# A running-sum kernel on eight cores: the copy of the last column moves from GpSimd to ScalarE, and two low parts of weights move to VectorE

## The chip, the cores and the metric

The kernel runs on the 8 cores of one Trainium2 chip. Each core works on one of the 8 sequences of the batch, with all weights, and no core talks to another. The metric is the device time of the slowest core in microseconds (us). Before the change three runs gave 331.32, 331.57 and 331.69 us; the median is 331.57 us.

## The reference, cut to what matters

Per sequence there are T = 2048 tokens of C = 512 channels. `xn` is the normalised input, H = 16 heads have D = 32 channels each.

```python
xn = (x - mean(x)) / sqrt(var(x) + 1e-5)
# attention with running sums
q, k, v = split(xn @ Wqkv.T + bqkv)
q = elu(q * scale) + 1;  k = elu(k * scale) + 1
k_cumsum  = cumsum(k, axis=time)
kv_cumsum = cumsum(k * v, axis=time)
denom = clip(sum_over_head(q * k_cumsum), 1e-3, None)
attn  = (q * kv_cumsum / denom) @ Wproj.T + bproj
# channel mixing
xr = mu_r * xn + (1 - mu_r) * xn_prev          # xn_prev: one token earlier
xk = mu_k * xn + (1 - mu_k) * xn_prev
ffn = sigmoid(xr @ W_r.T) * (relu(xk @ W_k.T) ** 2 @ W_v.T)
out = x + attn + ffn
```

## The kernel before, in words

**Tiling.** Channels lie on the 128 partitions in CB = 4 blocks, tokens along the free side. The 2048 tokens are done in 4 groups (g = 0 to 3) of G = 512. Each group runs the same 28 jobs on TensorE, in the order of the list `JOBS`: job n is one block e of 128 output channels of one matrix. Job 0 is k of block 0, then v0, q0, k1, v1, q1, the four f (the reference's W_k) as jobs 6 to 9, k2 to q3 as jobs 10 to 15, then r0 (16), w0 (17), r1 (18), w1 (19), r2 (20), w2 (21), r3 (22), w3 (23), and the four projections p as jobs 24 to 27.

**Three passes.** Every operand is split into a high part, rounded to the fast matmul type, and a low part, the rest: `lo = whole - hi`. A product is three matmuls of 512 tokens: high by high, high weight by low operand, low weight by high operand. With four input blocks a job is 12 matmuls. ScalarE makes the high parts (`w_high(n)`, `xk_high`, `xr_high`, `ka_high`, `y_high`), GpSimd most of the low parts (`w_low(n)`, `xk_low`, `xr_low`, `ka_low`, `y_low`). The low parts of the 28 weight blocks are made once, in group 0, between the other work: those of the list `W_LO_POOL` on GpSimd, the rest on VectorE. A tensor named `pair` holds xk or xr or xn, by place; `w_lo<-w_raw,w_hi` in a row is one `w_low(n)`, `ka_lo` is `ka_low`, `y_lo<-y_raw` is `y_low`.

**Running sums.** For each block e, VectorE makes k (`k_whole`, line 764), the product with v (line 770) and then two scans over the 512 tokens, of k and of kv (`running_sums`, line 775), into `y_raw`. The scan starts from `carry[:, e]`, the last column of the same block's sums in the group before. GpSimd's `times_q(g, e)` first waits for both scans, copies their last columns (128 partitions x 2 numbers) into `carry` (line 316), and then, after VectorE's q (`q_whole`, line 782), multiplies both sums in place by q (lines 319 and 320). The copy must come first, as the product overwrites the column; hence the wait for `carry_done`. VectorE's `divide(g, e)` follows, then the high and low part of y.

**What sets the order.** Each engine has one instruction list, written out by hand: group 0 in full, groups 1 to 3 by a loop. An engine takes its list strictly in order, and a wait for a semaphore holds up all that stands behind it. PSUM has 8 banks; the jobs take 7 of them in turn, so job n needs the bank of job n-7 read out (job 7 needs the bank of k0, read by the first scan). `weights_ready(n)` makes TensorE wait in group 0 for the low part of the weights of job n; the parts of one engine are counted, so job 17 waits for the GpSimd count that `w_low(17)` completes, and job 22 for the VectorE count that `w_low(22)` completes.

Of the kernel before, what the change touches and what calls it, by code (L numbers as in the profile page):

```python
# [8 lines left out]
ACT = mybir.ActivationFunctionType  # L9
# [10 lines left out]
G = 512  # L20
CB = 4
# [18 lines left out]

W_BATCHES = [(0, 1), (1, 2), (2, 3), (3, 4), (4, 8), (8, 12), (12, 16), (16, 22), (22, 28)]

W_LO_POOL = [0, 1, 2, 3, 4, 5, 8, 9, 10, 11, 12, 13, 14, 15, 16, 17, 19, 21, 23, 25, 27]
W_LO_DVE = [n for n in range(NJ) if n not in W_LO_POOL]

VEC_Q, VEC_K, VEC_V, VEC_MU_R, VEC_MU_K, VEC_PROJ = range(6)
# [2 lines left out]
def program(nc, x_tok, x_t, weights, vectors, out_t):  # L49
# [15 lines left out]
    with ExitStack() as ctx:  # L65
        def sb(name, shape, dt=F32):
            return ctx.enter_context(nc.sbuf_tensor(name, shape, dt))
# [21 lines left out]
        y_raw, y_hi_lo = low_part("y", [P, 2, CB, G])  # L89
# [13 lines left out]
        carry = sb("carry", [P, CB, 2])  # L103
# [32 lines left out]
        k_act, k_done, kv_done, kcs_done, kvcs_done = sem("k_act"), sem("k_done"), sem("kv_done"), sem("kcs_done"), sem("kvcs_done")  # L136
# [132 lines left out]
        def _(pool):  # L269
# [3 lines left out]
            def w_low(n):  # L273
                pool.wait_ge(w_hi_ready, n + 1)
                minus_hi(w_lo[:, n], w_raw[:, n], w_hi[:, n]).then_inc(w_lo_pool, 1)
# [35 lines left out]
            def times_q(g, e):  # L311

                i = CB * g + e
                pool.wait_ge(kcs_done, i + 1)
                pool.wait_ge(kvcs_done, i + 1)
                pool.tensor_copy(carry[:, e].unsqueeze(2), y_raw[:, :, e, G - 1:G]).then_inc(carry_done, 1)  # L316
                pool.wait_ge(q_done, i + 1)
                pool.wait_ge(carry_done, i + 1)
                pool.tensor_tensor(kk(e), kk(e), qq[:], ALU.mult).then_inc(qk_done, 1)  # L319
                pool.tensor_tensor(kv(e), kv(e), qq[:], ALU.mult).then_inc(num_done, 1)  # L320
# [26 lines left out]
                w_low(n)  # L347
            for c in range(CB):
                xk_low(0, c)
            w_low(8)  # L350
            w_low(9)
            times_q(0, 0)
            w_low(10)
            w_low(11)
# [75 lines left out]
        def _(act):  # L430
            def w_high(n):
                first, end = W_BATCHES[w_batch(n)]
                if n == first:
                    act.wait_ge(w_loaded[w_batch(n)], 16)
                act.activation(w_hi[:, n], w_raw[:, n], ACT.Copy).then_inc(w_hi_ready, 1)  # L435
# [4 lines left out]
            def mean_row(g):  # L440

                act.wait_ge(rows_loaded, 16 * g)
                act.wait_ge(xr_done, CB * g)
                act.activation(spare, rows[:, 0], ACT.Copy).then_inc(mean_spare, 1)
# [33 lines left out]
            def xr_high(g, c):  # L478
                hi, lo, raw = k_pair(g)
                act.wait_ge(xr_done, CB * g + c + 1)  # L480
                round_hi(hi[:, c], raw[:, c]).then_inc(xr_hi_done, 1)
# [12 lines left out]
            def tile_copy(t):  # L494
                act.wait_ge(xs_lo_done, t + 1)
                act.activation(tile_of(xn[:, :, PAD:PAD + G], t), x_T(t), ACT.Copy).then_inc(xn_done, 1)

            def half_relu(g, e):

                ex_free(act, g, "f", e)  # L500
                act.wait_ge(mm["f"], CB * g + e + 1)
                act.activation(ex_of("f", e), bank(g, "f", e), ACT.Relu, scale=0.5).then_inc(relu_done, 1)
# [14 lines left out]
            def k_feature(g, e):  # L517
                exp_relu(g, "k", e, k_exp, k_act)

            def v_evict(g, e):  # L520
                if e == 0 and g > 0:
                    act.wait_ge(mm["p"], CB * g)
                act.wait_ge(mm["v"], CB * g + e + 1)
                act.activation(kv(e), bank(g, "v", e), ACT.Identity, bias=vec(VEC_V, e)).then_inc(v_act, 1)

            def q_feature(g, e):
                exp_relu(g, "q", e, q_exp, q_act)

            def y_high(g, e):
                act.wait_ge(y_done, CB * g + e + 1)  # L530
                round_hi(y_hi_lo[:, 0, e], kv(e)).then_inc(y_hi_done, 1)
# [34 lines left out]
            k_feature(0, 1)  # L566
            w_high(12)
            w_high(13)
            v_evict(0, 1)
            w_high(14)  # L570
            w_high(15)
            q_feature(0, 1)
            w_high(16)
            w_high(17)
            half_relu(0, 0)
            w_high(18)
            ka_high(0, 0)
# [20 lines left out]
            w_high(22)  # L598
            w_high(23)
            k_feature(0, 3)  # L600
            v_evict(0, 3)
            w_high(24)
            w_high(25)
# [4 lines left out]
            tanh(0, 0)  # L608
            y_high(0, 1)
            mean_row(1)  # L610
            y_high(0, 2)
            tanh(0, 1)
            rstd_row(1)
# [11 lines left out]
            for g in range(1, GROUPS):  # L625
                k_feature(g, 0)
                v_evict(g, 0)
                q_feature(g, 0)
                k_feature(g, 1)
                v_evict(g, 1)  # L630
                q_feature(g, 1)
                half_relu(g, 0)
                half_relu(g, 1)
                ka_high(g, 0)
                y_high(g, 0)
                half_relu(g, 2)
                ka_high(g, 1)
                xr_before(g, 0)
                y_high(g, 1)
                half_relu(g, 3)  # L640
                ka_high(g, 2)
                ka_high(g, 3)
                xr_before(g, 1)
                xr_high(g, 0)
                k_feature(g, 2)
                xr_before(g, 2)
                xr_high(g, 1)
                v_evict(g, 2)
                xr_before(g, 3)
                xr_high(g, 2)  # L650
                q_feature(g, 2)
                xr_high(g, 3)
                k_feature(g, 3)
                v_evict(g, 3)
                q_feature(g, 3)
                y_high(g, 2)
                if g < LAST:
                    mean_row(g + 1)
                tanh(g, 0)
                if g < LAST:  # L660
                    rstd_row(g + 1)
                y_high(g, 3)
                if g < LAST:
                    xk_before(g + 1, 0)
                tanh(g, 1)
                for c in range(1, CB):
                    if g < LAST:
                        xk_before(g + 1, c)
                        xk_high(g + 1, c - 1)
                if g < LAST:  # L670
                    xk_high(g + 1, CB - 1)
                tanh(g, 2)
                tanh(g, 3)
                if g < LAST:
                    for c in range(CB):
                        xs_high(g + 1, c)

        @block.vector
        def _(dve):
# [70 lines left out]
            def w_low(n):  # L750
                dve.wait_ge(w_hi_ready, n + 1)
                dve.tensor_tensor(w_lo[:, n], w_raw[:, n], w_hi[:, n].bitcast(F32), ALU.subtract).then_inc(w_lo_dve, 1)  # L752
# [8 lines left out]
            def k_whole(g, e):  # L761

                dve.wait_ge(k_act, CB * g + e + 1)
                dve.scalar_tensor_tensor(bank(g, "k", e), ex_of("k", e), 1.0, bank(g, "k", e), ALU.min, ALU.add).then_inc(k_done, 1)  # L764
# [67 lines left out]
                token_shift(0, c, xk_prev, VEC_MU_K, xk_done)  # L832
            w_low(6)
            w_low(7)
            k_whole(0, 0)
            running_sums(0, 0)
            q_whole(0, 0)
# [247 lines left out]
```

## Time and profile before

| what | value |
|---|---|
| median of three runs | 331.57 us (331.32 to 331.69) |
| span of the profiled execution, slowest core (core 0) | 322.8 us |
| spans of the eight cores | 321.6 to 322.8 us |
| TensorE busy | 313.0 us |
| VectorE busy | 210.0 us |
| GpSimd busy | 199.3 us |
| ScalarE busy | 162.6 us |
| granted TensorE clock | full in all 40 slices |

The span is the time from a core's first to its last instruction in the one execution that was profiled. The device time of that execution is not on the page by itself; the median of the runs shown stands 8.8 us above the span (331.57 - 322.8), which is start and end around the program. The busy times say which engine is full on average; which wait counts is read from the order in time.

### The profile page before, as it was taken

What the parts mean: (1) busy time and instruction counts of PE and PEld (TensorE: products, weight loads), DVE (VectorE), ACT (ScalarE), POOL (GpSimd) and SP (SyncE); (2) the same over time, 40 slices, a digit from 0 to 9 for tenths busy, and PEclk for the clock granted to TensorE, in tenths of its full rate; (3) what the DMA queues carried; (4) which work ended last, traced back from release to release, by engine and by line L of the source; (5) the groups of instructions that cost most, each with busy time, mean ns of one, the idle gap of its engine ahead of it and who ended that gap; (6) DMA issues with size and microseconds to landing.
All of it is one profiled execution on the core that took longest, in us unless ns stands there. A gap on an engine that the chain in (4) does not pass through costs nothing.

```text
span 322.8 us, 3972 instructions; the slowest of 8 cores (321.6 to 322.8 us)
## 1 busy us (share of the span) xinstructions
PE 313.0 (97%) x1413; PEld 259.5 (80%) x1413; DVE 210.0 (65%) x308; ACT 162.6 (50%) x264; POOL 199.3 (62%) x182
## 2 busy tenths in 40 slices
PE   4799999999999999999999999999999999999996
PEld 3698888787888888888888888888888888888885
DVE  4775888999736876786424695789521586765113
ACT  3589979812824359526504437833902437842000
POOL 4459899999993188545850358745790328746410
PEclk9999999999999999999999999999999999999999
DMA  7999203240025032040025015040013100000002
GB/s 194 278 320 307 76 3 130 67 130 2 0 97 164 0 130 66 2 131 0 7 94 161 0 23 174 1 132 1 1 65 118 79 0 3 0 0 0 2 32 97
DMA packets 11475, 24.92 MB, mean 77 GB/s; under 512 B 1216, under 2 KB 1472, under 8 KB 10944
## 3 DMA queue, kind: packets, MB, share of 16 engines
q1 hardware_dynamic: 11456, 24.67, 24.1%
q8 instruction: 11, 0.18, 0.2%
q14 instruction: 8, 0.07, 0.1%
HBM read 20.46 MB, written 4.21 MB: 76 GB/s over the span
## 4 chain that ended last, share of the span: by engine, by line
PE 78%; DVE 9%; ACT 9%; issue 2%; DMA 1%; POOL 0%; ACTq 0%; DVEq 0%
PE psum L969 25%; PE psum L970 25%; PE psum L968 25%; ACT w_hi L435 2%; DVE w_lo L752 1%; ACT pair_hi L438 1%; PE psum L976 1%; ACT ex L513 1%; DMA res<-x_tok 1%; ACT psum L515 1%; DVE y_raw L775 1%; DVE xn L732 1%; DVE y_raw L793 1%; DVE y_raw L796 1%; ACT psum L463 1%
## 5 line engine op out<-in xcount | busy, mean ns | idle before, releaser
L968 PE MATMUL psum<-pair_hi,w_hi 128*128 128x512 f32 x304 | 118.5, 390 | 0.1
L969 PE MATMUL psum<-pair_lo,w_hi 128*128 128x512 f32 x304 | 118.4, 390 | 0.0
L970 PE MATMUL psum<-pair_hi,w_lo 128*128 128x512 f32 x304 | 118.4, 389 | 0.0
L968 PEld LDWEIGHTS psum<-pair_hi,w_hi 128*128 128x128 f32 x304 | 57.1, 188 | 12.6 <-issue 0.5
L969 PEld LDWEIGHTS psum<-pair_lo,w_hi 128*128 128x128 f32 x304 | 57.1, 188 | 11.9
L970 PEld LDWEIGHTS psum<-pair_hi,w_lo 128*128 128x128 f32 x304 | 57.1, 188 | 11.7
L513 ACT ACTIVATE ex<-psum,vecs 128x512 f32<-128x512 f32 x32 | 24.8, 774 | 51.7 <-PE psum L970 51.7
L271 POOL TENSOR_TENSOR pair_lo<-pair_raw,pair_hi 128x512 fp32r<-128x512 f32 x32 | 41.6, 1317 | 10.1 <-ACT pair_hi L438 9.8
L775 DVE TENSOR_TENSOR_SCAN y_raw<-ones,carry,psum 128x512 f32<-128x512 f32 x32 | 39.2, 1268 | 0.6
L319 POOL TENSOR_TENSOR y_raw<-y_raw,qq 128x512 f32<-128x512 f32 x16 | 20.7, 1295 | 20.6 <-DVE qq L782 19.7
L316 POOL COPY carry<-y_raw 128x2 f32<-128x2 f32 x16 | 3.5, 217 | 46.7 <-DVE y_raw L775 46.7
L748 DVE SCALAR_TENSOR_TENSOR pair_raw<-xn,vecs,psum 128x512 f32<-128x512 f32 x32 | 23.6, 744 | 12.0 <-ACT psum L463 9.6
L271 POOL TENSOR_TENSOR w_lo<-w_raw,w_hi 128x512 fp32r<-128x512 f32 x21 | 29.0, 1389 | 2.3 <-ACT w_hi L435 2.3
L807 DVE SCALAR_TENSOR_TENSOR res<-psum,vecs,res 128x512 f32<-128x512 f32 x15 | 11.2, 750 | 27.0 <-PE psum L970 21.9
L329 POOL TENSOR_TENSOR res<-res,ex 128x512 f32<-128x512 f32 x16 | 20.6, 1291 | 12.6 <-DVE ex L802 12.6
L764 DVE SCALAR_TENSOR_TENSOR psum<-ex,psum 128x512 f32<-128x512 f32 x16 | 11.1, 695 | 25.3 <-ACT psum L515 25.3
L271 POOL TENSOR_TENSOR y_lo<-y_raw,y_lo 128x512 fp32r<-128x512 f32 x16 | 23.0, 1436 | 6.3 <-ACT y_lo L438 6.3
L968 PE MATMUL psum<-ka_hi,w_hi 128*128 128x512 f32 x64 | 25.0, 391 | 0.7 <-issue 0.7
L970 PE MATMUL psum<-ka_hi,w_lo 128*128 128x512 f32 x64 | 24.9, 390 | 0.0
L969 PE MATMUL psum<-ka_lo,w_hi 128*128 128x512 f32 x64 | 24.9, 389 | 0.0
L515 ACT ACTIVATE psum<-psum,vecs 128x512 f32<-128x512 f32 x32 | 24.0, 751 | 1.1
L970 PE MATMUL psum<-y_lo,w_lo 128*128 128x512 f32 x60 | 23.4, 389 | 0.0
(78 smaller groups left out, 489.6 us busy)
## 6 DMA issues: line engine op xcount, KB each, us to landing
res<-x_tok SPq DMA_DIRECT2D x16, 256.0 KB, 4.6
res<-x_t SPq DMA_DIRECT2D x4, 1024.0 KB, 6.0
out_t<-res SPq DMA_DIRECT2D x15, 256.0 KB, 2.0
w_raw<-weights SPq DMA_DIRECT2D x3, 1024.0 KB, 13.7
w_raw<-weights SPq DMA_DIRECT2D x2, 1536.0 KB, 22.1
xn<-x_t SPq DMA_DIRECT2D x6, 512.0 KB, 5.5
rows<-stat_rows SPq DMA_DIRECT2D x3, 512.0 KB, 4.9
w_raw<-weights SPq DMA_DIRECT2D x4, 256.0 KB, 5.8
```

Of the source, the lines that this page charges most:

```text
L271: return pool.tensor_tensor(lo, whole, hi.bitcast(F32), ALU.subtract)
L319: pool.tensor_tensor(kk(e), kk(e), qq[:], ALU.mult).then_inc(qk_done, 1)
L329: pool.tensor_tensor(res[:, e], res[:, e], ex_of("r", e), ALU.add).then_inc(sum_done, 1)
L513: act.activation(ex_of(m, e), bank(g, m, e), ACT.Exp, bias=vec(kind, e), scale=scale_b).then_inc(exp_done, 1)
L515: act.activation(bank(g, m, e), bank(g, m, e), ACT.Relu, bias=vec(kind, e), scale=scale_b).then_inc(done, 1)
L748: dve.scalar_tensor_tensor(whole, body(c), vec(kind, c), shift_bank(g, kind, c), ALU.mult, ALU.add).then_inc(done, 1)
L764: dve.scalar_tensor_tensor(bank(g, "k", e), ex_of("k", e), 1.0, bank(g, "k", e), ALU.min, ALU.add).then_inc(k_done, 1)
L775: dve.tensor_tensor_scan(sums, ones[:].broadcast_to([P, G]), bank(g, m, e), carry[:, e, kind:kind + 1], ALU.mult, ALU.add).then_inc(done, 1)
L807: dve.scalar_tensor_tensor(res[:, e], bank(g, "p", e), vec(VEC_PROJ, e), res[:, e], ALU.add, ALU.add).then_inc(res_done, 1)
L968: pe.matmul(to, w_hi[:, n, c], hi[:, c], start=(c == 0), stop=False)
L969: pe.matmul(to, w_hi[:, n, c], lo[:, c], start=False, stop=False)
L970: return pe.matmul(to, w_lo[:, n, c], hi[:, c], start=False, stop=(c == CB - 1))
```

## The change

Four things are edited.

1. `times_q` on GpSimd loses its copy into `carry` and the two waits ahead of it. It still waits for `carry_done`.
2. ScalarE gets a function `keep_carry(g, e)` that waits for the two scans and makes the same copy. It is called four times in each group, at places written into ScalarE's list.
3. `w_low(8)` and `w_low(9)` leave GpSimd's list, where they stood between the last `xk_low` and the first `times_q`.
4. They enter VectorE's list behind `w_low(7)`, ahead of the first `k_whole`.

```diff
-W_LO_POOL = [0, 1, 2, 3, 4, 5, 8, 9, 10, 11, 12, 13, 14, 15, 16, 17, 19, 21, 23, 25, 27]
+W_LO_POOL = [0, 1, 2, 3, 4, 5, 10, 11, 12, 13, 14, 15, 16, 17, 19, 21, 23, 25, 27]
...
             def times_q(g, e):
                 i = CB * g + e
-                pool.wait_ge(kcs_done, i + 1)
-                pool.wait_ge(kvcs_done, i + 1)
-                pool.tensor_copy(carry[:, e].unsqueeze(2), y_raw[:, :, e, G - 1:G]).then_inc(carry_done, 1)
                 pool.wait_ge(q_done, i + 1)
                 pool.wait_ge(carry_done, i + 1)
...
+            def keep_carry(g, e):
+                act.wait_ge(kcs_done, CB * g + e + 1)
+                act.wait_ge(kvcs_done, CB * g + e + 1)
+                act.activation(carry[:, e].unsqueeze(2), y_raw[:, :, e, G - 1:G], ACT.Copy).then_inc(carry_done, 1)
...
# group 0, ScalarE: keep_carry(0, 0) behind w_high(13), keep_carry(0, 1) behind w_high(17),
# keep_carry(0, 2) behind k_feature(0, 3), keep_carry(0, 3) behind mean_row(1)
# groups 1 to 3, ScalarE: behind q_feature(g, 0), q_feature(g, 1), xr_high(g, 3), y_high(g, 2)
...
# VectorE
             w_low(6)
             w_low(7)
+            w_low(8)
+            w_low(9)
             k_whole(0, 0)
```

GpSimd's list in group 0, from the four low parts of xk to the second pair of products by q, before. Each row names the semaphores it waits for; `qq` is q, `carry` the last columns.

```order
L271 TENSOR_TENSOR pair_lo<-pair_raw,pair_hi 128x512 [waits xk_hi_done] x4
L271 TENSOR_TENSOR w_lo<-w_raw,w_hi 128x512 [waits w_hi_ready] x2
L316 COPY carry<-y_raw 128x2 [waits kvcs_done,kcs_done]
L319 TENSOR_TENSOR y_raw<-y_raw,qq 128x512 [waits carry_done,q_done]
L320 TENSOR_TENSOR y_raw<-y_raw,qq 128x512
L271 TENSOR_TENSOR w_lo<-w_raw,w_hi 128x512 [waits w_hi_ready] x2
L316 COPY carry<-y_raw 128x2 [waits kvcs_done,kcs_done]
```

The same place after the change:

```order
L271 TENSOR_TENSOR pair_lo<-pair_raw,pair_hi 128x512 [waits xk_hi_done] x4
L316 TENSOR_TENSOR y_raw<-y_raw,qq 128x512 [waits carry_done,q_done]
L317 TENSOR_TENSOR y_raw<-y_raw,qq 128x512
L271 TENSOR_TENSOR w_lo<-w_raw,w_hi 128x512 [waits w_hi_ready] x2
L316 TENSOR_TENSOR y_raw<-y_raw,qq 128x512 [waits carry_done,q_done]
```

Two low parts and both copies are gone, and the first product, now on line 316, follows the low parts of xk directly. Its wait for `carry_done` is now answered by ScalarE.

ScalarE's list in group 0 around the first copy, from the second k (`ex` is its exponential) to the second q, before:

```order
L513 ACTIVATE ex<-psum,vecs 128x512 [waits k_mm]
L515 ACTIVATE psum<-psum,vecs 128x512 [waits k_exp]
L435 ACTIVATE w_hi<-w_raw 128x512 [waits w_loaded6]
L435 ACTIVATE w_hi<-w_raw 128x512
L524 ACTIVATE y_raw<-psum,vecs 128x512 [waits v_mm]
L435 ACTIVATE w_hi<-w_raw 128x512 x2
```

The same place after the change:

```order
L513 ACTIVATE ex<-psum,vecs 128x512 [waits k_mm]
L515 ACTIVATE psum<-psum,vecs 128x512 [waits k_exp]
L430 ACTIVATE w_hi<-w_raw 128x512 [waits w_loaded6]
L430 ACTIVATE w_hi<-w_raw 128x512
L496 ACTIVATE carry<-y_raw 128x2 [waits kvcs_done,kcs_done]
L524 ACTIVATE y_raw<-psum,vecs 128x512 [waits v_mm]
```

The copy stands behind the high parts of weights 12 and 13 and ahead of v of block 1; all that follows on ScalarE, the second v first, comes after it. On VectorE a row of two `w_lo` ahead of the first k becomes a row of four.

## Rows read from the trace of the kernel before

Times are microseconds from the start of core 0's span. Shapes are partitions x elements. `xN` is the number of instructions merged in a row; a row's length runs from the first start to the last end.

**Rows 1.** The page's first part: busy time, share, instructions.
```profile
PE 313.0 (97%) x1413; PEld 259.5 (80%) x1413; DVE 210.0 (65%) x308; ACT 162.6 (50%) x264; POOL 199.3 (62%) x182
```

**Rows 2.** Busy time in two stretches: start:end, length, engines, clock, DMA.
```profile
24.60:59.60 35.00, 35.00 (x156) 28.88 (x155) 28.26 (x42) 32.63 (x56) 33.49 (x29) 1.00 0.35 116
78.00:146.00 68.00, 68.00 (x301) 56.31 (x300) 49.56 (x76) 36.18 (x58) 44.57 (x39) 1.00 0.22 70
```

**Rows 3.** TensorE in order of time: start, length, what, [idle before].
```profile
59.79 0.40 PE L970 MATMUL psum<-pair_hi,w_lo 128*128 128x512 f32 x1
60.94 0.47 PE L968 MATMUL psum<-ka_hi,w_hi 128*128 128x512 f32 x1 [0.75 <-issue]
...
74.41 0.39 PE L970 MATMUL psum<-ka_hi,w_lo 128*128 128x512 f32 x1
74.94 0.47 PE L968 MATMUL psum<-pair_hi,w_hi 128*128 128x512 f32 x1
```

**Rows 4.** GpSimd in order of time, 29 to 76 us.
```profile
29.43 2.54 POOL L271 TENSOR_TENSOR w_lo<-w_raw,w_hi 128x512 fp32r<-128x512 f32 x2
33.01 0.19 POOL L316 COPY carry<-y_raw 128x2 f32<-128x2 f32 x1 [1.03 <-DVE y_raw L775]
33.52 1.29 POOL L319 TENSOR_TENSOR y_raw<-y_raw,qq 128x512 f32<-128x512 f32 x1 [0.33 <-DVE qq L782]
...
38.51 0.21 POOL L316 COPY carry<-y_raw 128x2 f32<-128x2 f32 x1
38.86 1.30 POOL L319 TENSOR_TENSOR y_raw<-y_raw,qq 128x512 f32<-128x512 f32 x1
...
59.07 1.76 POOL L271 TENSOR_TENSOR w_lo<-w_raw,w_hi 128x512 fp32r<-128x512 f32 x1
60.78 0.65 POOL L316 COPY carry<-y_raw 128x2 f32<-128x2 f32 x1
61.57 1.30 POOL L319 TENSOR_TENSOR y_raw<-y_raw,qq 128x512 f32<-128x512 f32 x1
...
68.40 0.19 POOL L316 COPY carry<-y_raw 128x2 f32<-128x2 f32 x1
68.73 1.29 POOL L319 TENSOR_TENSOR y_raw<-y_raw,qq 128x512 f32<-128x512 f32 x1
...
72.95 1.30 POOL L271 TENSOR_TENSOR y_lo<-y_raw,y_lo 128x512 fp32r<-128x512 f32 x1
```

**Rows 5.** ScalarE in order of time, 25 to 39 us.
```profile
25.73 0.62 ACT L435 ACTIVATE w_hi<-w_raw 128x512 fp32r<-128x512 f32 x1
...
32.83 1.14 ACT L435 ACTIVATE w_hi<-w_raw 128x512 fp32r<-128x512 f32 x2
33.87 0.68 ACT L524 ACTIVATE y_raw<-psum,vecs 128x512 f32<-128x512 f32 x1
...
38.01 0.59 ACT L502 ACTIVATE ex<-psum 128x512 f32<-128x512 f32 x1
```

**Rows 6.** VectorE in order of time, 23 to 75 us.
```profile
23.42 0.69 DVE L752 TENSOR_TENSOR w_lo<-w_raw,w_hi 128x512 fp32r<-128x512 f32 x1
24.30 1.51 DVE L752 TENSOR_TENSOR w_lo<-w_raw,w_hi 128x512 fp32r<-128x512 f32 x1 [0.20 <-ACT w_hi L435]
28.88 0.70 DVE L764 SCALAR_TENSOR_TENSOR psum<-ex,psum 128x512 f32<-128x512 f32 x1 [3.06 <-ACT psum L515]
...
30.41 2.45 DVE L775 TENSOR_TENSOR_SCAN y_raw<-ones,carry,psum 128x512 f32<-128x512 f32 x2
...
59.63 1.75 DVE L752 TENSOR_TENSOR w_lo<-w_raw,w_hi 128x512 fp32r<-128x512 f32 x1
...
73.58 1.21 DVE L752 TENSOR_TENSOR w_lo<-w_raw,w_hi 128x512 fp32r<-128x512 f32 x1
```

**Rows 7.** Group 1: the last low part of xr, and TensorE after it.
```profile
131.58 1.29 POOL L271 TENSOR_TENSOR pair_lo<-pair_raw,pair_hi 128x512 fp32r<-128x512 f32 x1 [2.10 <-ACT pair_hi L438]
...
137.62 0.39 PE L968 MATMUL psum<-ka_hi,w_hi 128*128 128x512 f32 x1
```

More of the change, by code:

```diff
@@ L349, in _ @@
                 xk_low(0, c)
-            w_low(8)
-            w_low(9)
             times_q(0, 0)
@@ L568, in _ @@
             w_high(13)
+            keep_carry(0, 0)
             v_evict(0, 1)
@@ L574, in _ @@
             w_high(17)
+            keep_carry(0, 1)
             half_relu(0, 0)
@@ L600, in _ @@
             k_feature(0, 3)
+            keep_carry(0, 2)
             v_evict(0, 3)
@@ L610, in _ @@
             mean_row(1)
+            keep_carry(0, 3)
             y_high(0, 2)
@@ L628, in _ @@
                 q_feature(g, 0)
+                keep_carry(g, 0)
                 k_feature(g, 1)
@@ L631, in _ @@
                 q_feature(g, 1)
+                keep_carry(g, 1)
                 half_relu(g, 0)
@@ L652, in _ @@
                 xr_high(g, 3)
+                keep_carry(g, 2)
                 k_feature(g, 3)
@@ L656, in _ @@
                 y_high(g, 2)
+                keep_carry(g, 3)
                 if g < LAST:
```

## The prediction

> **What bounds the kernel now.** I read four views. First the page's busy times: TensorE is busy 313.0 us of a span of 322.8, no other engine over 210 [rows 1]. So TensorE sets the end, and an edit of the other engines counts only where TensorE waits. Second, busy time by stretch: from 78 us on TensorE is busy 68.00 us of 68.00 [rows 2], at 0.226 us a pass (68.00 / 301). Third, TensorE in order of time, for its holes. Behind the first 24.6 us, in which this change moves nothing, there are two. The last pass of job 16 starts at 59.79 and job 17 at 60.94, 1.15 us later where 0.23 is normal: 0.92 lost. Job 21's last pass starts at 74.41, job 22 at 74.94: 0.30 lost [rows 3]. Together 1.22 us; that is all the change can win there.
>
> Fourth, who ends these holes. Job 17 needs `w_low(17)`, GpSimd's at 59.07 + 1.76 = 60.83 [rows 4], 0.11 ahead of the job. Job 22 needs `w_low(22)`, VectorE's at 73.58 + 1.21 = 74.79 [rows 6], 0.15 ahead. GpSimd is the one behind the first: of the 35.00 us from 24.60 it is busy 33.49, so idle 1.51 [rows 2], and 1.03 + 0.33 of that lies just before 33.52 [rows 4]. From 33.52 to 60.83 it runs without a break worth naming. What decides is when this run starts, and what is in it.
>
> **The two low parts that move.** On GpSimd `w_low(8)` and `w_low(9)` take 2.54 us, from 29.43 to 31.97, and then GpSimd sits idle 1.03 us until the first sums are done [rows 4]. They stand ahead of the run, not in it: taking them off GpSimd moves the run by nothing, it only waits longer. On VectorE they fill an idle stretch. It ends `w_low(7)` at 25.81 and waits 3.06 us for the first k at 28.88 [rows 6]. The high part of weight 9 is there at 26.35 (25.73 + 0.62) [rows 5]. One low part costs VectorE 0.69 us while GpSimd is idle (23.42), 1.51 where GpSimd's low parts of xk run beside it (24.30), and 1.75 at worst (59.63) [rows 6]. Two then cost from 1.38 to 3.50 us. I take the row nearest in time and in what runs beside it, 1.51 each: 3.02, so they end at 28.83, just in time for 28.88; at 1.75 the first k is 0.43 late. The sums of block 0 end at 32.86 (30.41 + 2.45) [rows 6] and ScalarE's copy can't start before 33.87 (below), so 0.43 is covered. Job 7, which needs the first scan's bank (30.41 plus half of 2.45, so 31.7), starts at 24.60 + 36 passes x 0.227 = 32.8: 1.1 us to spare.
>
> The Trainium skill ("SBUF — State Buffer", section "Who interferes with whom") says that a VectorE instruction with both inputs in SBUF and a GpSimd instruction that reads SBUF exclude each other for the whole instruction. By that rule each of the two would wait for a full GpSimd low part and then run, an estimate of 1.27 + 0.69 = 1.96 us, and the first k would come 0.85 us late. The trace agrees in kind (0.69 against 1.51 and 1.75), with a smaller price; either way the sum below stands, and the rule is what would feed the slower rival.
>
> **The copy that moves.** ScalarE gets 16 small copies. The trace has none of that size on ScalarE. Bounds: nothing, and 0.59, ScalarE's 512-wide relu [rows 5]; nearest is the same tile copied by GpSimd, 0.19 [rows 4]. I take 0.19. The skill ("ScalarE: Activation LUTs", section "What ACT_TABLE_LOAD costs") gives 186 ns + 0.833 ns per element for an activation without pointer operands, an estimate of 188 ns here. No run shown has that form with two elements.
>
> (a) The first product. Before, it starts at 33.52, right behind q [rows 4]. Now it also needs ScalarE's copy, which stands behind the high parts of weights 12 and 13 and starts where v of block 1 starts today, 33.87 [rows 5]. With 0.19 and the 0.07 that a release takes (as from q's end to 33.52) the product starts at 34.13: the run begins 0.61 later (0.42 with a free copy, 1.01 with 0.59).
>
> (b) The second copy is inside the run: 38.51 to 38.86 [rows 4], 0.35 saved. ScalarE's own second copy starts near 38.01 + 0.19 [rows 5] and ends at 38.4, ahead of the second product's new start (38.86 + 0.61 - 0.35 = 39.12).
>
> So `w_low(17)` comes 0.61 - 0.35 = 0.26 later, at 61.09, and job 17 with it, at 61.20 (bounds: 0.07 and 0.66 later). ScalarE itself is 0.4 us later from 38 us on; the waits that follow on it (high parts of ka and xr) reach GpSimd well ahead of their turn in the run.
>
> (c) Behind `w_low(17)`. The third copy with its gap, 60.78 to 61.57, goes: 0.79 [rows 4]. But the VectorE low part that the copy had collided with (59.63, 1.75 us) now meets the product of line 319; I charge the stretch of `w_low(17)` over its normal length, 1.76 - 1.30 = 0.46. GpSimd stands at +0.26 - 0.79 + 0.46 = -0.07. The fourth copy, 68.40 to 68.73, saves 0.33: -0.40. `w_low(22)` on VectorE ends 0.55 behind the GpSimd low part at 72.95 (74.25 to 74.79), so I let it follow: 74.4. Job 22 without a wait now comes at 74.94 - 0.30 + 0.26 = 74.90. Its part is there 0.5 us before: the second hole closes.
>
> **The sum.** The first hole grows by 0.26 (partly at job 16, whose low parts of xr stand in the same run), the second, 0.30, goes: -0.04 on the span. Bounds: with +0.07 job 22 comes at 74.71, gain 0.23; with +0.66 loss 0.36. Groups 1 to 3 cost nothing: the tightest input there is the low part of xr in group 1, done at 132.87, for passes that start 0.68 before job w0's 137.62, so 136.94: 4.07 us to spare [rows 7], against copies of 0.19 each. The span of 322.8 stays 322.8. The 8.8 us around it (331.57 - 322.8) are not touched, so the median goes by the same difference: 331.57 - 0.04, and I say 331.5 us, no change.
>
> **The rivals.**
>
> *Faster: GpSimd's relief counts.* 2.54 us of low parts and four copies leave GpSimd in group 0, and if the run moved ahead with them, job 17 would find its part in time and both holes close: 331.57 - 1.22 = 330.35. For it: the run is unbroken and its end releases TensorE. Against it: the 1.03 us of idle time before the first copy and the 0.33 before the first product. Both say that VectorE's sums and q, not GpSimd's backlog, start the run. A half form, a copy that holds up nothing, gives only the 0.35 of (b) and the 0.30 of the second hole, 0.65, right at the edge of what can be told. 5 in 100.
>
> *Slower: the sums come so late that ScalarE's copy waits for them.* ScalarE takes its list in order. If the two low parts on VectorE end later than about 29.8 (sums then at 33.87), the copy waits, and v of block 1, which stands behind it, too. Every 0.1 beyond is 0.1 on GpSimd's run and on job 17. It shows as slower, 0.66 us, once the two end beyond 30.2, that is at 2.2 us each: 331.57 + 0.7 = 332.3. For it: VectorE's low parts beside GpSimd do stretch from 0.69 to 1.75. Against it: 1.75 is the largest that any of them took before. One more such stretch of 0.46 in the run itself would act the same way but stay under the mark. 6 in 100.
>
> *Slower: ScalarE's list in groups 1 to 3 is blocked by a copy that waits for scans.* The sums are made right behind v, and q's activations, which stand ahead of the copy, need a later job of TensorE. It needs over 4.07 us of delay [rows 7]. 1 in 100.
>
> **How the numbers follow.** 0.2% of 331.57 is 0.66 us, about what a measurement of this kernel can tell from no change. The forecast with all values inside its bounds (-0.23 to +0.36) is no change: 88 in 100. Faster 5 (the first rival), slower 7 (the two others). Three runs of before spread over 0.37 us, so the range for the time is the bounds with that spread on either side: 331.57 - 0.23 - 0.37 = 330.97 and 331.57 + 0.36 + 0.37 = 332.30; I give 331.0 to 332.2.
>
> **What would show it.** In the changed kernel's profile: GpSimd idle some 4 us before the first product, which starts near 34.1 and is released by ScalarE's copy; VectorE's row of low parts ends near 28.8; TensorE's hole at job 17 ends near 61.2, and none is left at job 22; from 78 us on TensorE is full. Wrong would be a first product at 33.5 or before, a `w_low(17)` that ends before 60.5 or after 61.6, a hole at job 22, or a new one in groups 1 to 3.

## The result and the profile after

The changed kernel takes 334.59 us (median of four runs beside four of before at 331.56). The ratio is 1.0079, with a 95% interval of 1.0062 to 1.0097: slower by 3.0 us at the median, where I had forecast no change, and outside the range of 331.0 to 332.2. Executions in which one die or both ran far slower (362.04 here, 346 to 371 later) are left out of every ratio.

The profile after, of a core with a span of 332.4 us: busy time and share of the span; the granted TensorE clock in tenths in 40 slices (PEclk); and one group of instructions, with the idle time before it:

```profile
PE 321.2 (97%) x1413; PEld 266.5 (80%) x1413; DVE 217.0 (65%) x310; ACT 165.2 (50%) x280; POOL 193.7 (58%) x164
...
PEclk9998899899999999889999999889999999999999
...
L978 PE MATMUL psum<-pair_hi,w_hi 128*128 128x512 f32 x304 | 121.3, 399 | 2.6 <-DVE w_lo L760 2.6
```

GpSimd is 5.6 us less busy than before [rows 1], as the removed work says. But there are two things that the page before did not have. The clock has slices of 8 tenths, and the last line says that TensorE idled 2.6 us for a low part made by VectorE. TensorE's busy time grew with the slower clock, so that number alone tells nothing; the idle time does.

This execution took 334.25 us, 1.85 more than its span. So what lies around the span is 1.85 us, and not the 8.8 us that the prediction took. The profiled execution of before (span 322.8, full clock) must then have taken some 324.6 us, which is not what was timed at 331.57. Its timed runs very likely had stretches of lower clock too. Experiment e4 comes back to this.

**Where the time went.** The changed kernel, core 2, in order of time (start, length, engine, what, [idle before <- what ended it]). From 58 us on these are all rows that VectorE and GpSimd start up to 68 us, with two of TensorE's:

```profile
24.16 4.88 DVE L760 TENSOR_TENSOR w_lo<-w_raw,w_hi 128x512 fp32r<-128x512 f32 x3 [0.20 <-ACT w_hi L430]
...
33.74 0.19 ACT L496 ACTIVATE carry<-y_raw 128x2 f32<-128x2 f32 x1
34.07 1.29 POOL L316 TENSOR_TENSOR y_raw<-y_raw,qq 128x512 f32<-128x512 f32 x1 [3.88 <-ACT carry L496]
...
58.81 6.04 DVE L804 SCALAR_TENSOR_TENSOR y_raw<-y_raw 128x512 f32<-128x512 f32 x1
59.26 1.31 POOL L271 TENSOR_TENSOR w_lo<-w_raw,w_hi 128x512 fp32r<-128x512 f32 x1
60.50 1.31 POOL L316 TENSOR_TENSOR y_raw<-y_raw,qq 128x512 f32<-128x512 f32 x1
61.74 1.31 POOL L317 TENSOR_TENSOR y_raw<-y_raw,qq 128x512 f32<-128x512 f32 x1
62.99 1.32 POOL L271 TENSOR_TENSOR w_lo<-w_raw,w_hi 128x512 fp32r<-128x512 f32 x1
64.22 0.69 POOL L290 COPY xn<-xn 128x4 f32<-128x4 f32 x1
64.78 3.14 DVE L760 TENSOR_TENSOR w_lo<-w_raw,w_hi 128x512 fp32r<-128x512 f32 x1
64.86 1.28 POOL L271 TENSOR_TENSOR w_lo<-w_raw,w_hi 128x512 fp32r<-128x512 f32 x1
65.90 0.43 PE L980 MATMUL psum<-ka_hi,w_lo 128*128 128x512 f32 x1
66.11 1.26 POOL L271 TENSOR_TENSOR y_lo<-y_raw,y_lo 128x512 fp32r<-128x512 f32 x1
67.84 0.68 DVE L772 SCALAR_TENSOR_TENSOR psum<-ex,psum 128x512 f32<-128x512 f32 x1
68.06 0.52 PE L978 MATMUL psum<-pair_hi,w_hi 128*128 128x512 f32 x1 [1.73 <-DVE w_lo L760]
```

The row at 58.81 is the one to see. VectorE's multiplication by the reciprocal in `divide(0, 1)` (line 804; line 796 before) takes 6.04 us. It starts while GpSimd makes its last low part of xr. GpSimd then issues four long instructions back to back, and only at its short copy of 128x4 (64.22, line 290) does VectorE's instruction end. The next on VectorE, `w_low(18)`, takes 3.14 us and ends only after GpSimd has run dry at 67.37. Job 18 needs that low part: TensorE's first pass comes 2.16 us after the one before it, where 0.26 is normal at this clock. The k of block 3 is late as well, and so its q, for which GpSimd waits 5.10 us, until 72.47. I call this the **lockout**.

The same place before the change, core 1, GpSimd and VectorE:

```profile
58.45 2.35 DVE L796 SCALAR_TENSOR_TENSOR y_raw<-y_raw 128x512 f32<-128x512 f32 x1
58.94 1.28 POOL L271 TENSOR_TENSOR w_lo<-w_raw,w_hi 128x512 fp32r<-128x512 f32 x1
60.17 0.68 POOL L316 COPY carry<-y_raw 128x2 f32<-128x2 f32 x1
60.73 0.68 DVE L752 TENSOR_TENSOR w_lo<-w_raw,w_hi 128x512 fp32r<-128x512 f32 x1
60.99 1.58 POOL L319 TENSOR_TENSOR y_raw<-y_raw,qq 128x512 f32<-128x512 f32 x1
```

Before, the step took 2.33 to 2.36 us on seven of the eight cores: it was already locked out for one low part, and it ended with the copy of the last column, which stretched from 0.19 to 0.68. Then GpSimd waited for its own copy to end (60.85 to 60.99), and VectorE's `w_low(18)` got in there. The change takes away both openings. After it the step takes 6.03 to 6.07 us on six of the eight cores, 2.29 on core 0 and 1.05 on core 5. I had read core 0 only, the one core of before that was not locked out. There the low part behind the step took 1.75 [rows 6], and the step itself 1.08:

```profile
58.62 1.08 DVE L796 SCALAR_TENSOR_TENSOR y_raw<-y_raw 128x512 f32<-128x512 f32 x1
```

The Trainium skill ("SBUF — State Buffer", section "Who interferes with whom") says that a VectorE instruction with two inputs in SBUF contends with a GpSimd instruction that reads SBUF, that the side which issues first keeps the shared ports for its whole instruction, and that issue order decides who blocks. The trace agrees that the loser stands still for whole instructions, and differs in the order. On core 1 before, VectorE's step starts at 58.45, GpSimd's `w_low(17)` at 58.94, and yet VectorE is held for it (2.35 us). After the change it is held for four that all start later than it does (6.04 us).

### The profile page after: what moved, and what is told of

It reads as the page before. It is cut to its first block, busy times and chain, and to the rows that moved or that the text cites. A ratio compares the mean times of both kernels' runs of the same rounds, so it can differ in the third digit from the quotient of the medians.

```text
span 332.4 us, 3972 instructions; the slowest of 8 cores (325.3 to 332.4 us)
## 1 busy us (share of the span) xinstructions
PE 321.2 (97%) x1413; PEld 266.5 (80%) x1413; DVE 217.0 (65%) x310; ACT 165.2 (50%) x280; POOL 193.7 (58%) x164
## 4 chain that ended last, share of the span: by engine, by line
PE 85%; DVE 9%; ACT 3%; issue 2%; DMA 1%; POOL 0%; DVEq 0%; ACTq 0%
PE psum L978 27%; PE psum L979 27%; PE psum L980 27%; PE psum L1000 3%; DVE y_raw L804 2%; DVE w_lo L760 1%; PE psum L986 1%; DMA res<-x_tok 1%; DVE y_raw L783 1%; DVE xn L740 1%; PE psum L994 1%; ACT psum L471 1%; ACT pair_hi L433 1%; ACT ka_hi L433 1%; DVE res L705 0%
## 5 line engine op out<-in xcount | busy, mean ns | idle before, releaser
L978 PE MATMUL psum<-pair_hi,w_hi 128*128 128x512 f32 x304 | 121.3, 399 | 2.6 <-DVE w_lo L760 2.6
L980 PE MATMUL psum<-pair_hi,w_lo 128*128 128x512 f32 x304 | 121.2, 399 | 0.0
L979 PE MATMUL psum<-pair_lo,w_hi 128*128 128x512 f32 x304 | 121.1, 398 | 0.0
L978 PEld LDWEIGHTS psum<-pair_hi,w_hi 128*128 128x128 f32 x304 | 59.0, 194 | 15.6 <-issue 3.4
L980 PEld LDWEIGHTS psum<-pair_hi,w_lo 128*128 128x128 f32 x304 | 59.0, 194 | 12.3
L979 PEld LDWEIGHTS psum<-pair_lo,w_hi 128*128 128x128 f32 x304 | 59.1, 194 | 12.1
L271 POOL TENSOR_TENSOR pair_lo<-pair_raw,pair_hi 128x512 fp32r<-128x512 f32 x32 | 42.4, 1342 | 10.1 <-ACT pair_hi L433 10.0
L271 POOL TENSOR_TENSOR w_lo<-w_raw,w_hi 128x512 fp32r<-128x512 f32 x19 | 25.5, 1349 | 4.3 <-ACT w_hi L430 4.3
L978 PE MATMUL psum<-y_lo,w_hi 128*128 128x512 f32 x60 | 23.3, 389 | 0.0
L979 PE MATMUL psum<-y_lo,w_hi 128*128 128x512 f32 x60 | 23.3, 389 | 0.0
```

The costliest lines, as they stand in the source:

```text
L271: return pool.tensor_tensor(lo, whole, hi.bitcast(F32), ALU.subtract)
L978: pe.matmul(to, w_hi[:, n, c], hi[:, c], start=(c == 0), stop=False)
L979: pe.matmul(to, w_hi[:, n, c], lo[:, c], start=False, stop=False)
L980: return pe.matmul(to, w_lo[:, n, c], hi[:, c], start=False, stop=(c == CB - 1))
```

## The experiments

Three theories stood at the start: the lockout (from moving the copy), a clock that the two extra low parts pull down, and a clock that has nothing to do with the change. Sizes are for the whole program.

### Each half of the change, on a chip with a lower clock

All four kernels of this group ran on one chip, with before at 344.98 us (344.50 to 345.59, 13 runs).

**e1: the changed kernel once more.** No edit.

> The changed kernel again, beside the kernel before on one chip. If the loss belongs to the program, the ratio is 1.006 to 1.010 again, and most cores show the last step of block 1's division on VectorE (line 804, near 58.8 us) at 6.0 us instead of some 2.3, with a TensorE hole of 1.7 to 2.1 us near 68. If it belonged to the chip or the moment of the first runs, the ratio is within 0.998 to 1.002.

Measured: 345.06 us (344.85 to 345.55): no difference. The slow cores of both kernels have the clock at 0.81 from 20 to 179 us. VectorE on one such core of the changed kernel, core 4:

```profile
58.34 5.97 DVE L804 SCALAR_TENSOR_TENSOR y_raw<-y_raw 128x512 f32<-128x512 f32 x1
```

Its busy time in the stretch (start:end, length, then TensorE, TensorE's loads, VectorE, ScalarE, GpSimd, clock, DMA share, GB/s):

```profile
60.00:80.00 20.00, 20.00 (x77) 16.62 (x77) 19.62 (x21) 7.85 (x15) 16.28 (x14) 0.81 0.23 77
```

The lockout is there (5.97 us), yet TensorE is busy 20.00 of 20.00 us. The low part behind it starts at 64.23 and ends at 66.15, and at 0.81 TensorE comes to job 18 so late that it is ready. In the same execution two cores kept the clock: core 6, where the step took 1.07 us, has a span of 322.8, and core 7, where it took 6.06, one of 329.0. So the lockout can cost a core 6.2 us, but on this chip the slowest core was another, and hid it.

**e2: the two low parts alone.**

```diff
-            w_low(8)      # GpSimd, ahead of times_q(0, 0)
-            w_low(9)
+            w_low(8)      # VectorE, behind w_low(7); both out of W_LO_POOL
+            w_low(9)
```

> Only the two low parts move to VectorE; GpSimd keeps its copies of the last column. Theory A (the copies were the openings at which VectorE got the port it shares with GpSimd; without them it is locked out): ratio 0.999 to 1.001, the last step of block 1's division takes 2.4 us at most on every core, no TensorE hole over 1.3 us behind 25 us. Theory B (VectorE's two low parts, from 25.7 us beside busy ScalarE, GpSimd and TensorE, draw the granted clock down to 0.81): the clock of this kernel has the 0.81 stretch from some 24 us on that the profile of before lacks, and it takes most of the loss, ratio 1.005 or more.

Measured: 345.34 us (345.01 to 345.49, 6 runs), with the step of `divide(0, 1)` at most 2.32 us on any core.

**e3: the copy on ScalarE alone.**

```diff
-                pool.tensor_copy(carry[:, e].unsqueeze(2), y_raw[:, :, e, G - 1:G]).then_inc(carry_done, 1)
+                act.activation(carry[:, e].unsqueeze(2), y_raw[:, :, e, G - 1:G], ACT.Copy).then_inc(carry_done, 1)
```

(with its waits, at the places of the change)

> Only the copies move to ScalarE; the two low parts stay on GpSimd. Theory A: the whole loss is here, ratio 1.006 to 1.010, the last step of block 1's division takes 6.0 us on most cores and the low part behind it 3.1 us, with a TensorE hole of 1.7 to 2.1 us near 68. Theory B: ratio 0.999 to 1.001, clock at full from 24 us on. My sum on record would give -0.1 to +0.4 us.

Measured: 345.30 us (344.94 to 370.84, 5 runs), with the step at 5.97 to 6.00 us on five of eight cores. In time all three are one with before, so the ratios that I expected for e1 and e3 were missed. In the trace the lockout follows the copy and not the low parts.

**e4: before once more**, as a measure of the chip.

> The kernel before, unchanged, for the granted clock and the span of each run. Theory C (the 0.81 stretches are common to both kernels and only the one profiled execution of before was without them; its timed runs had them): ratio 1.000, time near 331.5, spans near 329.7 with mean clocks near 0.97, about 1.8 us between span and time. If the stretches belong to the change: spans near 322.8 at clock 1.000 and 8.8 us between span and time, also in the timed runs.

Measured: 344.91 us (11 runs), ratio 1.000 (0.9986 to 1.0014). The 331.5 us that I expected belonged to the first chip; this one is slower. The spans and clocks of two of its cores, both on one die:

```profile
core 0: 322.0 us, clock 1.000
...
core 2: 342.8 us, clock 0.913
```

The kernel before shows the same stretches of 0.81, without a single edit. The theory that the two low parts draw the clock down fell here. It also shows how before can have been timed at 331.57 with a profiled span of 322.8: one kernel has spans of 322 and of 343 us within one execution (four cores of each kind here), by the clock that each core was granted, and the page's span is one draw of these.

### The halves at full clock: all weights zero

The weights handed to the chip are zero in these kernels (`"weights": np.zeros((NJ, P, CB, P), dtype=np.float32)`), with the same program. On one chip, where before with its own weights took 345.01 us:

**e5: before, zero weights.**

> The kernel before, same device program, with all weights zero, so every product is zero. It is meant to take the 0.81 stretches of the granted clock away and show both kernels at full clock. Expected: clock 1.000 on all cores, spans of 321.5 to 323.5 us, time about 324.7 us (span + 1.9), TensorE's two holes behind 25 us of 0.5 and 0.6 us on most cores. If the stretches stay, the spans are near those of the kernel with its own weights.

Measured: 324.89 us (324.67 to 325.01), clock 1.000 on all cores.

**e6: the changed kernel, zero weights.**

> The changed kernel, same device program, with all weights zero. Theory A (VectorE locked out of the shared port until GpSimd pauses): at full clock the last step of block 1's division takes 6.0 us on most cores, TensorE's hole near 67.6 us is 4.5 us and the clock falls to 0.5 behind it for some 7 us, as on the one full-clock core of the first repeat with a lockout; spans up to 329, time about 330.9 us, 6 us over the kernel before with zero weights. My sum on record: within 0.4 us of it.

Measured: 331.32 us (330.88 to 331.81), 6.43 more than e5, or 2.0%. The step took 6.04 to 6.06 us on the five cores with spans of 328.7 to 329.2; the three others have 322.0 to 323.3.

The Trainium skill ("TensorE: Matmul & The Clock Gate", section "Seeing it yourself") tells of a current limiter that takes a die to 13/16 of the clock once three of its cores run dense matmuls, and that zero operands don't trip it. The rows agree on the size, 0.81, and on zero weights, 1.000 on the same chip. They differ in two things: in e4 the clock fell on cores 2 and 3 while cores 0 and 1 of the same die kept 1.000, and it was back at 1.00 from 182 us on with TensorE still busy all the time (cores 2 and 4 of e4, 138.00 of 138.00 us). One chip did not follow (e13 below): there all eight cores held 1.0 with the real weights in 17 of 19 executions of before.

**e7: one opening given back.** The changed kernel with a short copy of data nobody reads, and a wait for its own end, behind `w_low(17)`:

```diff
             w_low(17)
+            pool.tensor_copy(pause[:], mean_rstd[:, HEAD - 2:HEAD]).then_inc(paused, 1)
+            pool.wait_ge(paused, 1)
             times_q(0, 2)
```

> The changed kernel with zero weights and one extra copy of two columns on GpSimd, into a tile nobody reads, between w_low(17) and the third product, with a wait for that copy's own end. ScalarE still makes all copies that count. Theory A: this is the opening that the removed copy gave; the last step of block 1's division takes 2.4 us at most on every core, no hole over 1.3 us, time within 0.5 us of the kernel before with zero weights. Rival (it is ScalarE's later copies or the shifted list as such, not the missing opening): lockout of 6.0 us stays, time near 331.

Measured: 324.85 us (324.60 to 325.14), as e5. GpSimd and VectorE of core 4:

```profile
59.08 2.31 DVE L808 SCALAR_TENSOR_TENSOR y_raw<-y_raw 128x512 f32<-128x512 f32 x1
60.78 0.66 POOL L368 COPY pause<-mean_rstd 128x2 f32<-128x2 f32 x1
61.32 0.68 DVE L764 TENSOR_TENSOR w_lo<-w_raw,w_hi 128x512 fp32r<-128x512 f32 x1
61.52 1.64 POOL L318 TENSOR_TENSOR y_raw<-y_raw,qq 128x512 f32<-128x512 f32 x1
```

More work and one more wait on GpSimd, and the kernel is 6.5 us faster than e6. The step is back at 2.31 on this core, and at 2.34 at most on all.

**e8: the short copy without the wait.** GpSimd has another short copy that it must make anyway, `edge(1)` (128x4). It moves ahead:

```diff
             w_low(17)
+            edge(1)
             times_q(0, 2)
             w_low(19)
-            edge(1)
             w_low(21)
```

> The changed kernel with zero weights; GpSimd's copy of the edge columns (128x4, no wait for its own end) moves from behind w_low(19) to between w_low(17) and the third product. Nothing is added. If a short instruction alone lets VectorE in: as with the extra copy and its wait, division's last step 2.4 us at most, time within 0.5 us of the kernel before with zero weights. If only a drained queue does (a wait for GpSimd's own result), the step waits on, up to the next pause of GpSimd: over 6 us, and the time is 331 or more.

Measured: 331.35 us (331.25 to 331.58): the time of e6, not of e7. GpSimd and VectorE of core 3:

```profile
58.73 2.33 DVE L804 SCALAR_TENSOR_TENSOR y_raw<-y_raw 128x512 f32<-128x512 f32 x1
60.42 0.69 POOL L290 COPY xn<-xn 128x4 f32<-128x4 f32 x1
60.98 6.84 DVE L760 TENSOR_TENSOR w_lo<-w_raw,w_hi 128x512 fp32r<-128x512 f32 x1
61.06 1.29 POOL L316 TENSOR_TENSOR y_raw<-y_raw,qq 128x512 f32<-128x512 f32 x1
```

This tells the two openings apart. The short copy lets in one VectorE instruction: the step ends after 2.33 us. The next one, `w_low(18)`, is then itself locked out, for 6.84 us, and on all eight cores. What e7 has and e8 lacks is GpSimd's wait for its own result, and there the second got in. (The copies of e7 and e8 also differ in width, 2 and 4 columns; no run changes the wait alone.) `times_q` before the change held both openings, by accident.

**e9: the copy alone, and e10: the low parts alone, zero weights** (edits as e3 and e2, on another chip).

> Zero weights, full clock; only the copies move to ScalarE, the two low parts stay on GpSimd. Theory A (the removed copies were the opening): the whole loss is here: time 330.9 to 331.6 us against 324.9 for the kernel before with zero weights, division's last step of 6.0 us and a TensorE hole of 4.5 us on the cores that lose the port, clock 0.5 behind it. Rival (the loss needs both edits, as the two low parts shift VectorE by some tenths): 324.6 to 325.3.

> Zero weights, full clock; only the two low parts move to VectorE. Theory A, and the term of my sum for this edit (nothing): 324.6 to 325.2 us, no step over 2.4 us, holes of 0.5 and 0.6 us. Rival: VectorE's later sums push GpSimd's run, 325.5 or more.

Measured: e9 331.43 us (330.83 to 332.51), the step 6.04 to 6.06 us on five cores; e10 324.82 us (324.71 to 325.85), the step 2.31 to 2.35 on all. The whole loss is the copy's; the two low parts cost nothing that can be told.

### Another order, and the lockout with the real weights

**e11: another order, zero weights.** If the two holes before [rows 3] are what can be won, then the copies should stay on GpSimd, and the low parts should move for their due times:

```diff
# GpSimd, group 0: w_low(8), w_low(9) leave; the rest moves up
-            times_q(0, 0)
             w_low(10)
             w_low(11)
-            times_q(0, 1)
+            times_q(0, 0)
             w_low(12)
+            times_q(0, 1)
...
# VectorE, group 0: w_low(8), w_low(9) behind w_low(7), and
             divide(0, 2)
+            w_low(22)
             mix(0, 0)
...
-            w_low(22)
             divide(0, 3)
-            mix(0, 1)
             w_low(24)
+            mix(0, 1)
```

> Zero weights, full clock. The copies stay on GpSimd (the opening is kept), the two low parts are on VectorE as in the change, and GpSimd's idle time ahead of the first product, which they leave, is filled: w_low(10) and w_low(11) come before the first product and w_low(12) before the second; on VectorE w_low(22) and w_low(24) come ahead of the work of the next group. Expected from the traces: w_low(17) ends near 58.6 us instead of 60 to 61, so TensorE's hole at job 17 goes, a hole of 0.4 us may come at job 18, time 323.8 to 324.3 against 324.9. If VectorE is locked out at another place, a step over 3 us and a time above 326.

Measured: 323.82 us (323.61 to 324.19).

**e12: the same order, the real weights**, on the same chip at 0.81:

> The same reordered program with its own weights, beside the kernel before. On a chip whose clock is at 0.81 from 20 us on, TensorE has no hole there to fill, so the ratio is 0.999 to 1.001; on one at full clock in that stretch it would be 0.997.

Measured: 345.08 us, ratio 0.9997 (0.9984 to 1.0011). At the lower clock there are no holes to close: from 24 to 80 us TensorE is busy 56.00 of 56.00 us on core 5 of e12, as it is in the kernel before, core 2 of e4 (columns as in e1):

```profile
24.00:80.00 56.00, 56.00 (x215) 46.54 (x215) 48.44 (x68) 40.56 (x69) 54.11 (x46) 0.81 0.35 109
```

The last three ran on another kind of chip: it mostly held the full clock with the real weights, with before at 324.72 us (median of 19 runs).

**e13: the changed kernel a third time.**

> The changed kernel with its own weights once more. The size depends on the clock in the stretch from 55 to 80 us. Where it is at 0.81 there, no hole and a ratio of 0.999 to 1.001; where it is at full for most of that stretch, as in the first comparison, 1.006 to 1.010; never at full on all cores, where it would be 1.02.

Measured: 331.00 and 331.31 us (two others 370.77 and 370.80), ratio 1.0202 (1.0182 to 1.0223): the 1.02 of the expectation, on a chip with the full clock that it took to be out of reach. The lockout shows on seven of eight cores, with spans of 328.0 to 329.2; core 7, where the step took 1.07 us, has 323.1. Core 1, TensorE in order of time, and busy time by stretch (columns as in e1):

```profile
63.04 0.39 PE L980 MATMUL psum<-ka_hi,w_lo 128*128 128x512 f32 x1
67.79 0.77 PE L978 MATMUL psum<-pair_hi,w_hi 128*128 128x512 f32 x1 [4.37 <-DVE w_lo L760]
68.36 0.63 PE L979 MATMUL psum<-pair_lo,w_hi 128*128 128x512 f32 x1
68.78 0.63 PE L980 MATMUL psum<-pair_hi,w_lo 128*128 128x512 f32 x1
...
73.48 0.42 PE L979 MATMUL psum<-ka_lo,w_hi 128*128 128x512 f32 x1
```

and by stretch:

```profile
67.00:74.00 7.00, 6.21 (x16) 4.89 (x17) 6.79 (x10) 0.21 (x1) 1.90 (x3) 0.53 0.34 108
...
80.00:320.00 240.00, 240.00 (x1061) 198.72 (x1060) 148.04 (x218) 111.53 (x187) 134.70 (x107) 1.00 0.14 49
```

Here is the full price. Job 18 starts 67.79 - 63.04 = 4.75 us after the pass before it instead of 0.23: 4.52 lost. And behind this idle stretch the clock is granted at 0.53 on average from 67 to 74 us, that is, mostly the lower level of 1.2 GHz. The passes come 0.43 us apart instead of 0.227, until 73.48: 13 of them take 73.48 - 67.79 = 5.69 us instead of 13 x 0.227 = 2.95, so 2.74 are lost. A new hole of 0.26 stands at job 16 (the (a) and (b) of the prediction, below), and the hole of 0.58 at job 22 that most cores had before is gone. The sum is 4.52 + 2.74 + 0.26 - 0.58 = 6.94, against 6.0 to 7.5 between the span of 329.2 and those of e5 (full clock too), 323.2 to 321.7.

**e14: the opening given back, real weights** (edit as e7).

> The changed kernel with its own weights and the extra copy and wait on GpSimd between w_low(17) and the third product. Theory A: ratio 0.999 to 1.001 on any chip, as the loss of the change is the missing opening alone. If the first comparison's loss had another cause than the lockout, the ratio is that of the changed kernel beside it.

Measured: ratio 1.0024 (1.0010 to 1.0037), where at most 1.001 was expected: a small miss. The step is back at 2.32 to 2.34 us on all eight cores, so the opening takes away 1.8 of the 2.0 points of loss. Cores 6 and 3 show a hole of 1.45 and 1.49 us at job 22, where most cores had 0.58 before, and have the two longest spans (323.7 and 323.1). VectorE on core 6:

```profile
71.66 2.53 DVE L744 TENSOR_TENSOR xn<-xn,psum 128x512 f32<-128x512 f32 x4 [0.73 <-DMA xn<-x_t]
74.11 1.67 DVE L764 TENSOR_TENSOR w_lo<-w_raw,w_hi 128x512 fp32r<-128x512 f32 x1
```

`w_low(22)` stands behind the centring of the next group's x, which waits for its load. That this is the whole 0.24% is not settled.

**e15: the other order, real weights** (edit as e11).

> The reordered program with its own weights again: 0.999 to 1.001 where the clock is at 0.81 in the stretch, 0.996 to 0.999 where it is at full for most of it.

Measured: 323.75 us, ratio 0.9972 (0.9962 to 0.9983). It beats both kernels: 0.9 us under before. GpSimd and TensorE of core 0:

```profile
57.74 1.30 POOL L271 TENSOR_TENSOR w_lo<-w_raw,w_hi 128x512 fp32r<-128x512 f32 x1
...
59.87 0.39 PE L970 MATMUL psum<-pair_hi,w_lo 128*128 128x512 f32 x1
60.10 0.39 PE L968 MATMUL psum<-ka_hi,w_hi 128*128 128x512 f32 x1
...
62.59 0.39 PE L970 MATMUL psum<-ka_hi,w_lo 128*128 128x512 f32 x1
63.02 0.47 PE L968 MATMUL psum<-pair_hi,w_hi 128*128 128x512 f32 x1
```

`w_low(17)` ends at 59.04 instead of 60.83 [rows 4], and job 17 follows its predecessor by 0.23 us. All that is left of the two holes is 0.20 at job 18. That is 1.22 - 0.20 = 1.02 on core 0, against 0.97 between the medians: the prediction's account of what could be won was right.

## Why the prediction was wrong, point by point

**What bounds the kernel: right.** TensorE's holes in group 0 are what can be won, and e15 won them. But in the kernel before, on cores 1 to 7 they were about 0.5 and 0.6 us, not core 0's 0.92 and 0.30. Those different numbers, for the same program, were the sign that something in this place falls out differently from core to core.

**The two low parts: right.** Forecast 3.02 us for the two, with their end at 28.83. On core 2 the row of three low parts ends at 29.04 (24.16 + 4.88). It holds up nothing; e10 shows 324.82 against 324.89 for the pair without any edit, on two chips.

**(a) and (b): right.** ScalarE's copy takes 0.19 us, as taken. The first product starts at 34.07 behind 3.88 us of idle time, released by the copy (forecast 34.13). `w_low(17)` ends at 60.57 on core 2, 0.19 later than on core 2 before (60.38); 0.26 later was forecast, and the 61.09 missed only because core 0's low part of before had been stretched to 1.76. On a core at full clock that keeps the port, the whole sum holds. Core 7 of e13, TensorE:

```profile
59.30 0.39 PE L980 MATMUL psum<-pair_hi,w_lo 128*128 128x512 f32 x1
59.77 0.50 PE L978 MATMUL psum<-pair_hi,w_hi 128*128 128x512 f32 x1
...
60.34 0.39 PE L980 MATMUL psum<-pair_hi,w_lo 128*128 128x512 f32 x1
61.50 0.47 PE L978 MATMUL psum<-ka_hi,w_hi 128*128 128x512 f32 x1 [0.77 <-issue]
```

There are 0.24 lost at job 16, 0.93 at job 17 and nothing at job 22: 1.17 us, where 0.92 + 0.26 and a closed second hole were forecast. It is one core of eight in that execution.

**(c): the step that failed.** It said "the third copy with its gap, 60.78 to 61.57, goes: 0.79", and charged 0.46 for the collision that remains. It took both as times of GpSimd. The copy's 0.65 instead of 0.19 was the trace of another engine getting in, and the gap behind it the time in which the next one did. The price of their removal falls not on GpSimd, which did get faster, but on VectorE: the step goes from 2.35 to 6.04, `w_low(18)` from 0.68 to 3.14, and job 18, of which the sum does not speak, waits 4.52 us at full clock (e13) and 1.90 on core 2 of the first chip. "The second hole closes" failed with it where that row can be read: core 2 has a hole at job 22 (0.83 us idle, behind `w_low(22)`), since all of VectorE's list comes later. On e13's core 1, where TensorE is late by 4.5 us and more, there is none. That core 0, the slowest one, was the core on which the step had not lost was bad luck; the rows of the other seven cores would have shown it.

**The Trainium skill's rule that I weighed was put to the wrong place.** I used mutual exclusion to price the two moved low parts in an idle stretch, where it cost nothing. It bore on the place where a short instruction and a wait were taken out of a long unbroken run.

**Groups 1 to 3: right.** On e13's core 1 TensorE is busy 240.00 of 240.00 us from 80 us on.

**"The 8.8 us around the span" was wrong.** They are 1.7 to 1.9 in every run that has both numbers; the rest was very likely clock. It did not enter the difference, but it hid that the timed runs were not at full clock, which on other chips decides whether the lockout costs 0 or 2%.

**The rivals.** Both slower ones had other causes: neither the wait of ScalarE's copy nor its blocked list is seen. The right one, VectorE held off by an unbroken GpSimd, was on no list.

**Why only 0.8% on the first chip.** In the profiled execution of the changed kernel two pairs of cores differ in the lockout and not in the clock:

```profile
core 0: 325.3 us, clock 0.983
core 1: 327.9 us, clock 0.983
...
core 4: 330.8 us, clock 0.973
core 5: 328.4 us, clock 0.972
```

Cores 0 and 5 have no hole at job 18, as the step took 2.29 and 1.05 us; cores 1 and 4 have 6.03 and 6.06. In each pair the granted clocks of the same stretches are within 0.01 of each other. The lockout costs 2.6 and 2.4 us, inside the 2.1 to 3.2 us that the interval of the first comparison gives. It is less than e13's 6, as a clock of 0.81 ahead of job 18 brings TensorE there later: the last pass of job 17 starts at 65.90 on core 2, and at 63.04 on e13's core 1. Core 2, columns as in e1:

```profile
55.00:66.00 11.00, 11.00 (x44) 9.04 (x42) 10.82 (x9) 9.14 (x17) 11.00 (x10) 0.81 0.21 51
```

So its hole is 2.16 - 0.26 = 1.90 us and not 4.52, and no stretch of 1.2 GHz follows it: from 66.00 to 80.50 the granted clock is 0.95.

**What stays open.** First, the clocks of before's timed runs on that chip were not seen; that they had such stretches too is argued from their 331.57 us. Second, why VectorE loses. In the fourteen profiles with GpSimd's list of before or after in this place (112 cores) the step of `divide(0, 1)` starts 0.39 to 0.54 us before the end of GpSimd's low part of xr and loses on 88; with the order of e11, e12 and e15 it starts 0.97 to 1.14 us before the end of a product and loses on none of 24. Within one execution cores with the same lead, to a hundredth of a microsecond, fall on either side (0.52 in e13). Nor is an opening always needed: on core 0 of the changed kernel VectorE lost once, for `w_low(17)`, and then got in between two long instructions of GpSimd (2.29 us). What in the ports decides it was not found.

## What to carry to other kernels

An instruction that takes longer than its kind (0.65 where 0.19 is its own time) marks a place where two engines share something: before taking it away, ask who got in beside it, and look at the other engine's rows on all cores, since one core may be the lucky one. A long unbroken run of GpSimd instructions that read SBUF can hold VectorE off to its end. Here a short instruction let in one of VectorE's, and a wait for GpSimd's own result the next. Compare kernels on a chip at the same granted clock, and take time less span first: it was 1.7 to 1.9 us wherever both were of one execution here, and the 8.8 us at the start was a sign that profile and time were not of one kind of execution.

## What the hardware showed that I had not expected

- A VectorE instruction with both inputs in SBUF (0.94 to 1.08 us in this place where it does not lose) was held up to 6.07 us, and a 0.68 us low part 6.84 us, over four and five whole GpSimd instructions in a row. GpSimd's own were not stretched meanwhile (1.26 to 1.32 us each).
- A dummy copy of 128x2 with a wait behind it made the program 6.5 us faster (e7 against e6).
- In and behind a hole of 4.5 us TensorE was granted 1.2 GHz for 3.4 to 6.8 us, by core (e6, e9, e13); on core 1 of e13 this added 2.7 us.
- With one program and one set of inputs, the clock was 0.81 from 20 to 179 us on some chips (345 us), often on only two to six of the eight cores, and 1.0 throughout on another (324.7 us) in most executions. With zero weights it was 1.0 on both chips on which that was run.
